# Four-layer conditioned transformer: the second attention's modulation groups computed elsewhere, and the MLPs' first two blocks of units side by side

### What does this kernel compute?

```
# layer 0: attention, then MLP (first MLP), both modulated
ada = silu(cond) @ Wada.T + bada         -> gamma1, gamma2, scale1, scale2, shift1, shift2
x = x + attn(ln(x) * (scale1 + 1) + shift1) * gamma1
x = x + (gelu((ln(x) * (scale2 + 1) + shift2) @ Wfc1.T + b) @ Wfc2.T + b) * gamma2
# layer 1 (second attention): windowed, latent keys
scale, shift = cond @ W_ada.T + b_ada
x = x + attn1(ln(x) * (1 + scale) + shift) @ Wo.T
# layer 2 (third attention, last MLP)
x = x + attn2(rms(x) * w1 * (1 + cond @ tw1.T)) @ Wo.T
h = rms(x) * w2 * (1 + cond @ tw2.T)
x = x + (silu(h @ Wg.T) * (h @ Wu.T)) @ Wd.T
# layer 3: eight experts
scale, shift = silu(cond) @ emb_W + emb_b
x = x + silu(ln(experts(x)) * (1 + scale) + shift) @ out_W + out_b
```

### Which lines change?

- The second attention makes no groups in its steps any more. The products of L2_SCALE1 and L2_SCALE2 stand at the first MLP's end, in place of ten products that only warm TensorE; their weights are loaded after the MLP's block 3. Rows, sums and bias follow at the second attention's opening, with 3 + 5 warming products in place of 12.
- L3_SCALE and L3_SHIFT are made in the third attention, at its steps 2 and 10, with one slot for the weights. Their loads stand ahead of those of the last MLP's blocks 1 and 0 in SyncE's order.
- The first MLP's four warming products at its opening go.
- Both MLPs open with halves 0 and 1 of block 0 side by side: while a part of the input is waited for, half 1 takes the part before it. In the first MLP both halves are signalled together.

```diff
         if is1:
-            wmod = S.room(R, "wmod", [P, 2, NK, C], 0)
-            shift = S.sb("shift", [P, NK])
-            GROUPS = (L2_SCALE1, L2_SCALE2, L3_SCALE, L3_SHIFT)
+            rows = S.room(R, "rows", [P, 2, C], 0)
+            mod_rows, mod_sum, mod_done = (S.sem(n) for n in ("mod_rows", "mod_sum", "mod_done"))
+            GROUPS = (L2_SCALE1, L2_SCALE2)
...
-        if not is2:
+        if is2:
+            wmod = S.sb("wmod", [P, 1, NK, C])
+            shift = S.sb("shift", [P, NK])
+            GROUPS = (L3_SCALE, L3_SHIFT)
+        if not is1:
             NSLOT = wmod.shape[1]
...
-        MOD_AT = (26,) if is0 else (15, 18, 31, 34) if is1 else ()
+        MOD_AT = (26,) if is0 else () if is1 else (2, 10)
...
                     sp.dma_start(mask[:], D["sparse_mask"].rearrange("(t p) k -> p t k", p=P)).then_inc(small_in, 16)
-                    modulation_weights()
                     sp.dma_start(pre[:], D["l2a_w"]).then_inc(R.l2a_in, 16)
                 else:
+                    modulation_weights()
                     sp.dma_start(pre[0][:, 1], D["l2m_w"][1]).then_inc(R.l2m_in, 16)
                     sp.wait_ge(proj_done, len(MADE))
                     sp.dma_start(pre[0][:, 0], D["l2m_w"][0]).then_inc(pre_in, 16)
...
                 if is1:
-                    norm.tensor_all(pe)
+                    norm.tensor_warm(pe, 3)
+                    for n in range(2):
+                        pe.wait_ge(mod_rows, n + 1)
+                        modulation_sums(pe, R.pick, rows[:, n], psO[0][:, n * NK:(n + 1) * NK]).then_inc(mod_sum, 1)
+                    norm.tensor_warm(pe, 5)
+                    for k in range(NK):
+                        norm.tensor_turn(pe, k)
...
                 if is1:
+                    for n in range(2):
+                        act.activation(rows[:, n, :], R.mod_ps[n][:], ACT.Copy).then_inc(mod_rows, 1)
                     act.activation(early[:], R.zero[:], ACT.Exp)
...
                     norm.vector_rows(v)
+                    for n in range(2):
+                        v.wait_ge(mod_sum, 2)
+                        modulation_bias(v, R, GROUPS[n], psO[0][:, n * NK:(n + 1) * NK]).then_inc(mod_done, 1)
                     norm.vector_split(v)
...
                 for blk in range(3, NBLK):
                     sp.wait_ge(w_lo, NM * (blk - 2))
                     load(blk)
+                    if not swiglu and blk == 3:
+                        sp.wait_ge(mod_mm, 2)
+                        for n, g in enumerate((L2_SCALE1, L2_SCALE2)):
+                            sp.dma_start(R.l1_wmod[n][:], D["wmod"][g]).then_inc(R.l1_wmod_in, 16)
...
+                def first_products():
+
+                    def high(m, k):
+                        for w in (wh, wl):
+                            pe.matmul(psG[m][:, 0:N], mat(w, 0, 0, k, BLK)[:, m * P:(m + 1) * P], hTh[:, k, 0:N],
+                                      start=(k == 0 and w is wh), stop=False)
+
+                    def low(m, k):
+                        return pe.matmul(psG[m][:, 0:N], mat(wh, 0, 0, k, BLK)[:, m * P:(m + 1) * P], hTl[:, k, 0:N],
+                                         start=False, stop=(k == NK - 1))
+                    for k in range(NK):
+                        pe.wait_ge(norm.hi_done, k + 1)
+                        high(0, k)
+                        if k > 0:
+                            high(1, k - 1)
+                    high(1, NK - 1)
+                    for k in range(NK):
+                        pe.wait_ge(*norm.ready(k))
+                        mm = low(0, k)
+                    for k in range(NK):
+                        last = low(1, k)
+                    return last
...
-                        mm.then_inc(up_mm, 1)
+                        if s == 0 and m == 0 and not swiglu:
+                            mm.then_inc(up_mm, 2)
+                        elif s > 0 or swiglu:
+                            mm.then_inc(up_mm, 1)
...
                 if not swiglu:
-                    norm.tensor_warm(pe, 4)
                     for n in range(2):
...
-                for _ in () if swiglu else range(10):
-                    pe.matmul(psG[0][:], R.identr[:], hTh[:, 0, :], start=True, stop=True)
+                if not swiglu:
+                    pe.wait_ge(mod_read, 4)
+                    pe.wait_ge(R.l1_wmod_in, 4 * 16)
+                    for n, g in enumerate((L2_SCALE1, L2_SCALE2)):
+                        modulation_products(pe, R.c32, g, R.l1_wmod[n][:], psM[n])
```

More of the change, by code:

```diff
@@ L951, in latent_and_queries @@
                     mm.then_inc(proj_done, 1)
+                    pe.wait_ge(mod_done, 2)
                     product(banks[2], 0, 256, 1, lambda w, k: w3(w, 0, C, k)[:, 0:256]).then_inc(proj_done, 1)
@@ L2018, in up @@
                             if s == m == i == 0:
[L2019 to L2022, removed]
+                                mm = first_products()
+                            for k in () if s == i == 0 else range(NK):
                                 for j, (l, r) in enumerate(passes(wh, wl, hTh, hTl)):
@@ L2150, in _ @@
                             v.wait_ge(mod_sum, 3 + n)
-                            modulation_bias(v, R, GROUPS[2 + n], psM[n])
+                            modulation_bias(v, R, GROUPS[2 + n], psM[n]).then_inc(mod_read, 1)
                 if not swiglu:
```

### What did one profiled run look like?

One profiled execution on the slowest core, in us unless ns is written; L12 is line 12 of the kernel. 1 busy time (PEld: TensorE's weight loads), 2 busy tenths in 40 slices (PEclk: granted clock), 3 DMA queues, 4 the chain that ended last, 5 costly groups with the idle time before them and its releaser, 6 DMA issues. The chain is left out here.

```text
span 551.7 us, 10498 instructions; the slowest of 8 cores (545.0 to 551.7 us)
## 1 busy us (share of the span) xinstructions
PE 503.1 (91%) x3736; PEld 413.4 (75%) x3736; DVE 352.1 (64%) x1053; ACT 305.9 (55%) x720; POOL 137.0 (25%) x142
## 2 busy tenths in 40 slices
PE   7896989988998999999989999999778999999896
PEld 5695878756775588888868877778557779999685
DVE  3675686589667434534377776875679567686564
ACT  1445987778852633333035788985466354654351
POOL 0002583564110121731402430000043002121050
PEclk9898999999999999999999999999969999999999
DMA  8593000604201923320050062000600086450001
GB/s 225 184 227 118 1 2 1 231 20 146 85 2 27 328 76 118 112 77 0 0 193 1 2 230 97 1 2 2 227 3 1 1 315 227 156 219 1 20 2 38
DMA packets 9604, 51.29 MB, mean 93 GB/s; under 512 B 2256, under 2 KB 3152, under 8 KB 5456
## 3 DMA queue, kind: packets, MB, share of 16 engines
q1 hardware_dynamic: 9264, 50.60, 26.8%
q10 hardware_dynamic: 288, 0.02, 0.0%
HBM read 50.09 MB, written 0.52 MB: 92 GB/s over the span
## 5 line engine op out<-in xcount | busy, mean ns | idle before, releaser
L1358 ACT ACTIVATE l0a_prob<-l0a_prob,l0a_nmin 128x512 f32<-128x512 f32 x64 | 46.0, 720 | 9.6 <-DVE l0a_nmin L1570 9.5
L1570 DVE CUSTOM_DVE_ANT_0 l0a_prob<-l0a_psS,l0a_mask 128x512 f32<-128x512 f32 x64 | 42.6, 685 | 1.6 <-issue 1.6
L1141 PE MATMUL l0a_psT<-res_ident,l0a_prob 128*128 128x128 f32 x256 | 39.5, 276 | 0.9 <-ACT l0a_PT L1367 0.8
L2178 POOL TENSOR_TENSOR l0m_hidl<-l0m_hid,l0m_hidh 128x512 fp32r<-128x512 f32 x16 | 20.8, 1300 | 73.8 <-DVE l0m_hidh L2141 73.8
L2119 DVE TENSOR_TENSOR res_l0m_wl<-res_l0m_stage,res_l0m_wh 128x1024 fp32r<-128x1024 f32 x14 | 18.9, 1352 | 31.7 <-ACT res_l0m_wh L2079 31.7
L1141 PEld LDWEIGHTS l0a_psT<-res_ident,l0a_prob 128*128 128x128 f32 x256 | 30.3, 141 | 8.9 <-ACT l0a_PT L1367 2.9
L2024 PE MATMUL l2m_psG<-res_hTh,res_l2m_wh 128*128 128x256 f32 x124 | 34.7, 280 | 0.0
L1367 ACT ACTIVATE l0a_PT<-l0a_psT 128x512 f32<-128x512 f32 x48 | 28.4, 591 | 11.5 <-PE l0a_psT L1141 11.2
L2024 PE MATMUL l2m_psG<-res_hTh,res_l2m_wl 128*128 128x256 f32 x124 | 34.6, 279 | 0.0
L2024 PE MATMUL l2m_psG<-res_hTl,res_l2m_wh 128*128 128x256 f32 x124 | 34.6, 279 | 0.0
L2119 DVE TENSOR_TENSOR res_l2m_wl<-res_l2m_stage,res_l2m_wh 128x1024 fp32r<-128x1024 f32 x21 | 25.4, 1246 | 10.5 <-ACT res_l2m_wh L2079 10.4
(11 more groups left out here) (510 smaller groups left out, 1573.0 us busy)
## 6 DMA issues: line engine op xcount, KB each, us to landing
res_l2m_stage<-in_l2m_w SPq DMA_DIRECT2D x8, 1536.0 KB, 6.4
res_l0m_stage<-in_l0m_w SPq DMA_DIRECT2D x8, 1024.0 KB, 5.1
l1a_wmod<-in_wmod SPq DMA_DIRECT2D x4, 1024.0 KB, 7.0
res_l_raw<-in_l_w SPq DMA_DIRECT2D x1, 3072.0 KB, 16.4
res_l_raw<-in_l1a_w SPq DMA_DIRECT2D x1, 2432.0 KB, 16.3
res_l_raw<-in_l2a_w SPq DMA_DIRECT2D x1, 2304.0 KB, 12.6
cond_w<-in_wmod SPq DMA_DIRECT2D x2, 1024.0 KB, 11.9
l0a_wmod<-in_wmod SPq DMA_DIRECT2D x2, 1024.0 KB, 12.8
```

Source lines behind the costliest of these rows:

```text
L1141: mm = pe.transpose(psT[m % 2][:, c * P:(c + 1) * P], prob[:, m % NP, k0:k0 + P], R.ident[:])
L1358: act.activation(p, p, ACT.Exp, bias=nmin[:, n % NP:n % NP + 1], scale=-1.0, accum_out=ssum[:, n:n + 1]).then_inc(exp_done, 1)
L1570: v.tensor_tensor_reduce(prob[:, n % NP, 0:W], psS[n % NS][:, 0:W], other, -L.scale, BIG, ALU.add, ALU.min, nmin[:, n % NP:n % NP + 1]).th ...
L2178: pool.tensor_tensor(hidl[:, s % 2, m, :], hid[:, m, :], f32(hidh[:, s % 2, m, :]), ALU.subtract).then_inc(hl_done, 1)
```

### What were the times without the change?

| | before |
|---|---|
| time, median of 3 runs | 554.33 us (552.23 to 591.76) |
| profiled execution: time, span of its slowest core | 553.53 us, 551.7 us |
| spans of the eight cores | 545.0 to 551.7 us |
| TensorE busy | 503.1 us (91%), 3736 products |
| VectorE busy | 352.1 us (64%) |
| ScalarE busy | 305.9 us (55%) |
| GpSimd busy | 137.0 us (25%) |

### Faster or slower?

Slower: a run takes 1.1% more time than it did.

| | before | after |
|---|---|---|
| time, median | 554.33 us | 558.86 us (558.49 to 569.02) |
| ratio to before, 95% interval | | 1.0114 [1.0092, 1.0136] |
| profiled execution: time, span of its slowest core | 553.53, 551.7 us | 558.86, 557.1 us |
| TensorE busy | 503.1 us (91%) | 500.8 us (90%) |
| VectorE busy | 352.1 us (64%) | 353.5 us (63%) |

What follows compares the result with a forecast made beforehand. TensorE was taken to bound the first MLP and most of the second attention, a chain of waits the third; -6 + 0.3 + 6.5 + 2 - 1.6 - 0.5 = +0.7 us gave 555 us, range 549 to 561.

Steps and rivals of the forecast that it cites:

- Second attention: Second attention: four modulation groups leave TensorE's stream, about 7.2 us; with ScalarE's little room taken as -6 us.
- Third attention: Third attention: late requests make VectorE and the softmax chain wait for block 0, +6.5 us; the groups' work adds 2 us.
- VectorE's wait: Third attention: VectorE, in order, stands at its cast of block 0 for some 6.5 us, the softmax chain with it.
- the groups' own work: Third attention: ScalarE's extra copies and the second group's work add about 2 us.
- the landing time of block 0: Third attention: requests start near 399.8 us, 4.2 million bytes follow, and block 0 lands near 412.
- The other steps: Third attention: SyncE's requests start near 399.8 us, after the first group's products; VectorE stands at its cast of block 0.
- The forecast's slower path: Stall drops TensorE's clock, ScalarE's pace eats second attention's gain: +12 instead of 8.5, -3 instead of -6; 561 to 566 us.
- MLP openings: Both MLPs: TensorE's 0.38 us waits between high parts are filled, four warming products go; -1.6 us first, -0.5 last.
- +0.3 at the second attention's opening: First MLP's end: two groups replace ten warming products, in a gap where VectorE forms row statistics; +0.3 us at next opening.
- -0.5 at the last MLP: Last MLP's opening: TensorE's waits between high parts are filled, -0.5 us.

### Why the time rose: a load put behind a wait and behind other loads

The change moved four modulation groups out of the second attention, two of them into the third, and let both halves of each MLP's first block run side by side. It took the kernel from 554.33 to 558.86 us, ratio 1.0114 [1.0092, 1.0136]. The forecast was 555 us with a range of 549 to 561, +0.7 us from a gain and a loss that nearly cancel. The range held the time. Measured stage by stage the kernel lost 5.9 us, so the sum was short by 5.2: 4.0 in the third attention, 1.2 between the first MLP and the second attention's opening.

**Main cause.** The second attention gained 5.9 us and the third attention lost 12.5. In the third attention VectorE waited 8.1 to 12.2 us on the eight cores (mean 10.1) for the last MLP's block 0, which it casts between two row minima. The groups' weights have one slot, so SyncE holds the second load until the first group's products are done; the loads of the MLP's blocks 1 and 0 stand behind it in program order, and block 0 comes last. With the second group's load put behind the blocks, all work unchanged, the third attention fell from 80.0 to 68.9 us. With no group moved, and only the late requests and 1 MB in front of them put into the kernel before, the wait was 6.9 to 8.5 us and the time rose by the ratio 1.0168 [1.0122, 1.0214].

**Second attention: right.** The forecast was that the four groups leave TensorE's stream and about 6 us come back, a little less than their 7.2 us of issue time. From the first cast of its input to the last split ahead of the third attention it went from 94.1 to 88.1 or 88.2 us on every core, -5.9.

**Third attention: the mechanism was forecast, its size was not.** The forecast was +8.5 us: 6.5 for VectorE's wait and 2 for the groups' own work. It came to +12.5. The step that failed is the landing time of block 0. The forecast had block 0 land 12.2 us after the first of the three requests; with its 7.0 us for the 1 MB that leaves 5.2 us for both blocks behind it. On the slowest core it took 16.7 us, from 390.46 to 407.2. The loads landed one behind the other: the 1 MB after 7.6 us, block 1 12.0 us after its own request and block 0 another 4.4 us later. On the eight cores the 1 MB took 5.3 to 7.6 us and block 0 landed 8.7 to 9.7 us behind it, where the forecast left 5.2. So VectorE's wait came to 10.1 us instead of 6.5. The other steps held: the requests came 11.9 us after the stage's first ScalarE instruction (forecast 12.0), and VectorE stood at the cast 17.9 us after it (before: 17.4). The groups' work measured 1.5 us, the stage with the blocks asked for first (68.9) less the stage before (67.4). The rest, 80.0 - 67.4 - 10.1 - 1.5 = 1.0 us, goes with the wait: the run with the late requests alone also lost 0.9 us more than it waited (8.5 against 7.6). Over windows of ten microseconds the two lowest granted clocks of this stage, on each kernel's slowest core, were 0.54 and 0.61 (before: 0.66 and 0.83), around and behind 9.58 us in which TensorE stood; that the clock is the 1.0 us was not tried. The forecast's slower path, a loss of 12 here with only 3 of the second attention's 6 us gained, came half true: 12.5 here, but the whole gain there. Its terms add up to 561.5 us; the 566 that it gave as its upper end has no term behind it.

The Trainium skill bears on the queue: "DMA: Bandwidth & Descriptors", section "Queues, rings and completion order", says that SyncE owns one ring on each of the DMA engines and that on each of these descriptors are consumed in ring order, though completions need not keep the order of the requests. The trace agrees with the order: block 0, asked for 0.9 us after the 1 MB, landed last, some 4.4 us behind block 1 (core 6), and it landed last on all eight cores.

**MLP openings: the gaps were filled, and the clock took most of the gain back.** The forecast was -1.6 us at the first MLP (waits between the input's parts filled, four warming products gone), +0.3 at the second attention's opening and -0.5 at the last MLP. Two of three gaps are filled. First MLP, timeline of TensorE (core 6), where in the kernel before the second, third and fourth high part each waited 0.33 to 0.39 us:

```profile
181.67 0.51 PE L2033 MATMUL l0m_psG<-res_hTh,res_l0m_wh 128*128 128x512 f32 x1 [0.32 <-DVE res_hTh L290]
182.01 0.40 PE L2033 MATMUL l0m_psG<-res_hTh,res_l0m_wl 128*128 128x512 f32 x1
182.25 0.39 PE L2033 MATMUL l0m_psG<-res_hTh,res_l0m_wh 128*128 128x512 f32 x1
182.48 0.40 PE L2033 MATMUL l0m_psG<-res_hTh,res_l0m_wl 128*128 128x512 f32 x1
182.79 0.51 PE L2033 MATMUL l0m_psG<-res_hTh,res_l0m_wh 128*128 128x512 f32 x1
```

One wait is left; from 182.25 half 1 runs in the next gap. On the three cores whose clock stayed full at the second attention's opening, the stretch from the first MLP's cast to the second attention's fell from 100.9 to 99.9 to 100.1 us. On the other five the granted clock there was 0.84 and the stretch 100.8 to 101.5. Windows of the second attention's opening on core 6, after and then before (us; busy time and instructions of TensorE, its weight loads, VectorE, ScalarE and GpSimd; granted clock, DMA share, GB/s):

```profile
272.00:282.00 10.00, 8.66 (x57) 6.83 (x50) 6.71 (x24) 5.22 (x8) 0.39 (x1) 0.83 0.39 78
```

```profile
275.00:285.00 10.00, 9.18 (x49) 6.63 (x49) 6.22 (x15) 4.20 (x7) 0.00 (x0) 1.00 0.72 258
```

At this opening three warming products, sixteen instructions with one column each and five more warming products stand where twelve warming products of 512 columns stood, and ahead of it sixteen instructions of modulation products in place of ten warming products. TensorE stood for 1.34 us ahead of the opening (0.87 before, core 6). With six warming products put back behind the modulation products (and four at the first MLP's opening) the clock was full on seven cores of eight, but the stretch, with their own half microsecond, still took 100.5 us or more. So 0.8 to 1.5 us on five cores, which the forecast did not have, ate this stretch's gain: 100.8 us in the mean, 0.1 under the kernel before. The forecast's -1.6 also counted the four products taken from the first MLP's own opening; those lie ahead of the cast where the stretch begins, whose time differs by up to 6 us between cores, and what they gave was not measured. At the last MLP the stage from its first cast to the experts' first split went from 70.3 to 70.4 us (71.8 on one core) to 69.9 on all: the forecast 0.5 us.

**What the forecast left out** besides the queue: it gave no chance to the clock at two openings, the first MLP's (0.83 or lower on five cores, on one before) and the second attention's (0.84 on five, on none before). At the second, putting six warming products back left one core below full; at the first, putting four back left three cores at 0.83, and the cause there is open.

### What carries over to other kernels?

When a load is added to an issuing engine's program, read who stands behind it: a wait for a buffer slot ahead of unrelated loads delays all of them, and a prefetch that landed some 4 us before its use became a wait of 8 to 12 us. Put the load with the nearest deadline first and the one behind a slot last; here that order turns the changed kernel's third attention from 80.0 into 68.9 us with no work removed. Size a chain of loads by what each one adds behind the others: here two blocks, of a kind that lands in 6.4 us in the median, added 8.7 to 9.7 us behind the 1 MB, more than the 5.2 us forecast and less than the 12.8 of two landings in a row.

### What did the runs show of the hardware that was not expected?

Three loads asked for within 0.9 us, 4.2 million bytes in all, took 14.1 to 16.8 us to the last landing on the eight cores, which works out at about 250 to 300 GB/s a core, where the kernel before's loads of 1.5 MB landed in 6.4 us in the median. With one 1.5 MB block first in the queue it landed in 6.5 to 8.8 us, the next block in 9.8 to 14.0 and the 1 MB behind both in 11.8 to 16.7, so a load at the head keeps nearly its own time and the ones behind it pay.

The five warming products at the second attention's opening took 1.93 us on core 6 and 1.42 us on core 0 of the same execution, with granted clocks of 0.84 and 1.00 over the window from 271 to 282 us:

```profile
277.27 1.93 PE L250 MATMUL l1a_psS<-res_hTh,res_identr 128*128 128x512 f32 x5
```

```profile
278.77 1.42 PE L250 MATMUL l1a_psS<-res_hTh,res_identr 128*128 128x512 f32 x5
```

So in the same program some cores spend part of this window at the lower of the two clock levels (1.2 and 2.4 GHz) and others do not. The Trainium skill's "TensorE: Matmul & The Clock Gate", Part 1, says that the lower rate is the default and that activity releases it. The trace agrees in direction: with eight warming products in place of 22 at this point, half of the instructions added there streaming one column each, and 1.34 us in which TensorE stood where it had been 0.87 (core 6), five of eight cores are at the lower rate there for a time, none before.
